# Two layers of windowed attention on eight cores: value products behind later heads, x added by VectorE, one scatter for pad maxima and sums

### Which function is being tuned?

```python
def layer(x):                       # x: (8, 16, 16, 192)
    xn = layer_norm(x, n1_w, n1_b)
    win = windows(pad(xn), 14)      # padding rows and columns are zeros
    q, k, v = split_heads(win @ qkv_w + qkv_b)          # 12 heads x 16
    attn = (q * 16 ** -0.5) @ k.T
    attn = attn + rel_h(q)[:, :, :, :, None] + rel_w(q)[:, :, :, None, :]
    out = softmax(attn) @ v
    x = x + unwindow(out @ proj_w + proj_b)
    h = gelu(layer_norm(x, n2_w, n2_b) @ fc1_w + fc1_b)
    return x + (h @ fc2_w + fc2_b)
out = layer1(layer0(x))
```

### Which lines change?

- On TensorE, the ninth head's scores by key come before the first quad's value products, the twelfth head's before the second quad's. The last quad's value products are issued in one group instead of three heads and then one.
- VectorE writes x + bias directly into the PSUM halves where the projection accumulates (before: GpSimd computed the sum in SBUF, and four products with the identity brought it in).
- Pad maxima and pad sums lie in one tile and are scattered by one set of products, after the third pair of scores by query; one ScalarE copy takes both out.
- The bias products (v's bias through the projection) come after the second pad transposes, and ScalarE's copy of them after the pads' exponentials. The MLP's bias rows come before the transposes of the second normalisation.
- The fillers change in number: 1 to 3 ahead of the second pad transposes; 6 to 5 and 2 (first and second layer) ahead of the scores; 1 to 0 between the scores; 8 to 5 after the projection.

```diff
-FILL_FIRST, FILL_START, FILL_PADS, FILL_STACK, FILL_QUERY, FILL_NORM, FILL_SPLIT = 5, 2, 1, 6, 1, 8, 1
+FILL_FIRST, FILL_START, FILL_PADS, FILL_NORM, FILL_SPLIT = 5, 2, 3, 8, 1
+FILL_STACK, FILL_MLP = (5, 2), 5
...
-            def pads_out(l, j):
-
-                act.wait_ge(s_scat, 2 * l + j + 1)
-                act.activation(pad_t[:, j, :, :], scattered[j], ACT.Copy).then_inc(s_padt, 1)
+            def pads_out(l):
+                act.wait_ge(s_scat, l + 1)
+                act.activation(pad_t[:, :, :, :].rearrange("p j a h -> p a j h"), scattered, ACT.Copy).then_inc(s_padt, 1)
...
-                proj_bias_out(l)
                 pads_exp(l)
                 pads_exp2(l)
-                pads_out(l, 0)
-                pads_out(l, 1)
+                proj_bias_out(l)
+                pads_out(l)
...
+            def add_x(l):
+                dve.wait_ge(s_rmax, PAIRS * (l + 1))
+                dve.wait_ge(s_pb, l + 1)
+                dve.wait_ge(s_xc, l)
+                dve.tensor_tensor(both_summed, (x0, x1)[l][:, :, :], proj_bias[:, :].unsqueeze(1).broadcast_to([P, TILES, D]),
+                                  ALU.add).then_inc(s_xpb, 1)
...
                 pad_sums(l)
+                add_x(l)
                 for g in range(QUADS):
...
-            def projection_start(l):
-
-                pe.wait_ge(s_xpb, l + 1)
-                pe.wait_ge(s_rmax, PAIRS * (l + 1))
-                for a in range(TILES):
-                    pe.matmul(summed[a][:, 0:D], ident[:, :], x_pb[:, a, :], start=True, stop=False)
-
             def projection(l, g):
+                if g == 0:
+
+                    pe.wait_ge(s_xpb, l + 1)
                 pe.wait_ge(s_att, QUADS * l + g + 1)
...
             def fc2_start(l):
 
                 for a in range(TILES):
+                    pe.wait_ge(n_xw[1], TILES * l + a + 1)
                     pe.matmul(summed[a][:, 0:D], ones[0:1, :], row_vectors[l][0:1, R_FC2 - first_row[l], :], start=False, stop=False, skip_group_check=True)
...
                 pads_transposes(l, 0)
-                v_bias_projected(l)
 
                 pe.wait_ge(s_klo, GROUPS * (l + 1))
                 fill(FILL_PADS, H)
                 pads_transposes(l, 1)
-                fill(FILL_STACK, H)
+                v_bias_projected(l)
+                fill(FILL_STACK[l], H)
                 by_query(l, 0)
                 by_query(l, 1)
-                scatter(l, 0)
-                fill(FILL_QUERY, H)
                 by_query(l, 2)
-                scatter(l, 1)
+                scatter(l)
                 by_query(l, 3)
...
                 by_key(l, 7)
+                by_key(l, 8)
                 times_v(l, 0)
-                by_key(l, 8)
                 by_key(l, 9)
                 fold_pad_sums(l)
                 by_key(l, 10)
+                by_key(l, 11)
                 times_v(l, 1)
-                by_key(l, 11)
-                times_v(l, 2, 0, QUAD - 1)
-                times_v(l, 2, QUAD - 1, QUAD)
-                projection_start(l)
+                times_v(l, 2)
                 projection(l, 0)
                 projection(l, 1)
                 projection(l, 2)
-                fill(FILL_NORM, H)
+                fill(FILL_MLP, H)
+                fc2_start(l)
                 norm_transposes(1, l)
-                fc2_start(l)
```

More of the change, by code:

```diff
@@ L122, in build @@
         x1 = sb("x1", [P, TILES, D])
-        proj_bias, x_pb = sb("proj_bias", [P, D]), sb("x_pb", [P, TILES, D])
+        proj_bias = sb("proj_bias", [P, D])
         result = sb("result", [P, TILES, D])
@@ L144, in build @@
         pad_top0 = sb("pad_top0", [PADT, HEADS])
-        pack_max, pack_sum = sb("pack_max", [64, HEADS]), sb("pack_sum", [64, HEADS])
+        pack = sb("pack", [64, 2, HEADS])
+        pack_max, pack_sum = pack[:, 0, :], pack[:, 1, :]
         pad_t = sb("pad_t", [P, 2, TILES, HEADS])
@@ L168, in build @@
         q_banks, k_banks, rel_banks, v_bank = (E, F), (G, H), (C, DD), A
-        pad_banks, scatter_banks = (B, E), (F, H)
-        pair_scores, key_banks, tops_banks, av_banks = (AB, CD), (E, F, E, F, A, E, F, A, E, F, A, E), (G, G, C), (H, G, F)
-        bias_bank, fold_bank, summed = G, B, (C, DD)
+        pad_banks, scatter_bank = (B, E), F
+        pair_scores, key_banks, tops_banks, av_banks = (AB, CD), (E, F, E, F, A, E, F, A, E, F, A, E), (G, G, G), (H, G, F)
+        bias_bank, fold_bank, summed = G, B, (C[:, TOK:], DD[:, TOK:])
+        both_summed = CD[:, :].rearrange("p (t c) -> p t c", t=TILES)[:, :, TOK:TOK + D]
         norm1_spread = [bank[:, 0:D] for bank in (C, DD)]
@@ L174, in build @@
         pads = [bank[0:PADT, 0:2 * GR].rearrange("p (x k h) -> p x k h", x=GROUPS, h=GH) for bank in pad_banks]
-        pads_qb = scatter_banks[0][0:PADT, 0:HEADS]
-        scattered = [bank[:, TOK:TOK + TILES * HEADS].rearrange("p (a h) -> p a h", h=HEADS) for bank in scatter_banks]
+        pads_qb = scatter_bank[0:PADT, 0:HEADS]
+        scattered = scatter_bank[:, TOK:TOK + 2 * TILES * HEADS].rearrange("p (a j h) -> p a j h", j=2, h=HEADS)
         tops_t = [bank[0:P, 0:TOK] for bank in tops_banks]
@@ L307, in make_constants @@
                 pool.memset(v_ones[:, :, :, HD + 1:VW], 0.0).then_inc(s_set, 1)
-                pool.memset(pack_max[:, :], NEG).then_inc(s_set, 1)
-                pool.memset(pack_sum[:, :], 0.0).then_inc(s_set, 1)
+                pool.memset(pack_max, NEG).then_inc(s_set, 1)
+                pool.memset(pack_sum, 0.0).then_inc(s_set, 1)
                 for g in range(QUADS):
@@ L407, in top_parts @@
                 pool.tensor_tensor(lo.bitcast(F32R), top[:, :, heads], hi, ALU.subtract).then_inc(s_parts[g], 1)
[L409 to L413, removed]
             for l in range(LAYERS):
@@ L429, in _ @@
                 pads_weigh(l)
-                add_proj_bias(l)
                 top_parts(l, 0)
@@ L700, in tops @@
                 hi, lo = neg_top[g][:, :, 0:QUAD], neg_top[g][:, :, TOP_LO:TOP_LO + QUAD]
-                dve.wait_ge(s_padt, 2 * l + 1)
+                dve.wait_ge(s_padt, l + 1)
                 dve.wait_ge(s_rmax, PAIRS * l + 2 * (g + 1))
@@ L720, in pad_sums @@
                 dve.wait_ge(s_pfac, l + 1)
-                dve.wait_ge(s_padt, 2 * (l + 1))
+                dve.wait_ge(s_padt, l + 1)
                 dve.tensor_tensor(pad_sum[:, :, :], pad_arg[:, :, :], pad_t[:, 1, :, :], ALU.mult).then_inc(s_padsum, 1)
@@ L878, in pads_transposes, with scatter @@
                 last.then_inc(s_ptr, 1)
[L880 to L886, removed]
+            def scatter(l):
+                pe.wait_ge(s_pt0, l + 1)
+                pe.wait_ge(s_ptot, l + 1)
+                pe.wait_ge(s_misc, 16)
                 for a in range(TILES):
-                    last = pe.matmul(scattered[j][:, a, :], onehot[:, a * P:(a + 1) * P], (pack_max, pack_sum)[j][0:SPREAD, :],
+                    last = pe.matmul(scattered[:, a, :, :], onehot[:, a * P:(a + 1) * P], pack[0:SPREAD, :, :],
                                      start=True, stop=True)
@@ L925, in by_key @@
                 elif h == 1:
-                    pe.wait_ge(s_padt, 2 * l + 1)
+                    pe.wait_ge(s_padt, l + 1)
                 else:
@@ L946, in times_v @@
                 if g == 1:
-                    pe.wait_ge(s_negt, QUADS * l + 2)
+                    pe.wait_ge(s_negt, QUADS * (l + 1))
                 for c, at, count in ((1, NEAR, TOK), (0, 0, NEAR)):
@@ L983, in projection @@
                     last = pe.matmul(summed[a][:, 0:D], att[g][:, a * P:(a + 1) * P], wp[l][:, g, :],
-                                     start=False, stop=(g == QUADS - 1))
+                                     start=False, stop=(g == QUADS - 1), skip_group_check=True)
                     if g == QUADS - 1:
```

### What did one profiled run look like?

The page is one execution under the profiler, slowest core; times in us unless marked ns, Lnnn a source line. Parts: engine busy times, 40 slices in busy tenths (PEclk is TensorE's granted clock), DMA queues, the critical chain, the costliest instruction groups (busy, mean ns, idle before and its releaser), DMA issues.

```text
span 103.7 us, 1911 instructions; the slowest of 8 cores (101.9 to 103.7 us)
## 1 busy us (share of the span) xinstructions
PE 95.5 (92%) x705; PEld 75.3 (73%) x705; DVE 60.6 (58%) x159; ACT 43.1 (42%) x94; POOL 29.2 (28%) x62
## 2 busy tenths in 40 slices
PE   6797999989999999989997899989999999989990
PEld 2446999747798758569982799837698667749980
DVE  2444352569994798679636652548995477662010
ACT  0719461431279554026452282431249546023411
POOL 7459952235160000279302012227110000020000
PEclk9999999999999999999999999999999999999999
DMA  1970479538998996000000029940000000000002
GB/s 48 213 194 14 126 216 265 159 95 252 252 183 211 124 391 232 6 0 0 6 0 3 0 77 281 238 131 0 0 0 0 0 6 0 0 3 0 0 0 76
DMA packets 6785, 9.86 MB, mean 95 GB/s; under 512 B 934, under 2 KB 4439, under 8 KB 6776
## 3 DMA queue, kind: packets, MB, share of 16 engines
q1 hardware_dynamic: 6342, 9.51, 33.9%
q10 hardware_dynamic: 434, 0.24, 1.1%
HBM read 5.76 MB, written 0.20 MB: 57 GB/s over the span
## 4 chain that ended last, share of the span: by engine, by line
issue 32%; PE 31%; DVE 12%; POOL 9%; DMA 9%; ACT 2%; SPq 2%; POOLq 1%; DVEq 0%
PE bank_cd L864 9%; DVE row_max L693 8%; DMA qkv_in<-in_qkv_w 5%; PE bank_cd L1010 4%; PE bank_g L795 4%; DMA q_stack<-rel_lo 3%; PE bank_ab L795 3%; PE bank_e L795 3%; POOL w_hi L342 3%; PE bank_h L795 2%; PE bank_f L795 2%; POOL rel_heads L317 2%; PE bank_h L801 2%; DVE xn L624 2%; PE bank_ab L906 1%
## 5 line engine op out<-in xcount | busy, mean ns | idle before, releaser
L801 PE MATMUL bank_h<-blank 128*128 128x512 bf16 x49 | 14.6, 421 | 1.0 <-DVE blank L745 1.0
L303 POOL TENSOR_TENSOR norm_rstd<-norm_var,minus_half 128x2 f32<-128x2 f32 x4 | 2.8, 700 | 31.9 <-DVE norm_var L611 31.9
L801 PEld LDWEIGHTS bank_h<-blank 128*128 128x128 bf16 x49 | 5.0, 104 | 5.8 <-issue 1.4
L1010 PE MATMUL bank_cd<-w,hid 128*128 128x192 f32 x48 | 8.8, 326 | 0.0
L528 ACT ACTIVATE probs<-bank_e 128x480 f32<-128x480 f32 x10 | 5.7, 571 | 6.7 <-PE bank_e L939 6.7
L464 ACT ACTIVATE xn_hi<-bank_ab 128x256 fp32r<-128x256 f32 x8 | 2.8, 381 | 13.0 <-PE bank_ab L809 13.0
L1010 PEld LDWEIGHTS bank_cd<-w,hid 128*128 128x128 f32 x48 | 7.7, 190 | 0.0
L693 DVE TENSOR_REDUCE row_max<-bank_ab 128x4 f32<-128x1024 f32 x6 | 7.3, 1220 | 0.6 <-PE bank_ab L906 0.6
L693 DVE TENSOR_REDUCE row_max<-bank_cd 128x4 f32<-128x1024 f32 x6 | 7.3, 1212 | 0.0
L658 DVE TENSOR_TENSOR rel_lo<-bank_cd,rel_hi 84x512 fp32r<-84x512 f32 x4 | 2.7, 686 | 6.7 <-ACT rel_hi L493 6.7
L935 PE MATMUL bank_e<-q_stack,k_stack 128*128 128x224 f32 (+1 forms) x20 | 5.5, 297 | 0.0
(11 more groups left out here) (208 smaller groups left out, 253.3 us busy)
## 6 DMA issues: line engine op xcount, KB each, us to landing
w_in<-in_fc_w SPq DMA_DIRECT2D x2, 768.0 KB, 8.4
qkv_in<-in_qkv_w SPq DMA_DIRECT2D x6, 192.0 KB, 7.0
w<-in_fc_w SPq DMA_DIRECT2D x2, 576.0 KB, 10.0
q_stack<-q_hi SPq DMA_DIRECT2D x4, 192.0 KB, 2.8
k_stack<-k_hi SPq DMA_DIRECT2D x4, 192.0 KB, 3.3
q_stack<-rel_hi SPq DMA_DIRECT2D x4, 168.0 KB
q_stack<-rel_lo SPq DMA_DIRECT2D x4, 168.0 KB
wp<-in_proj_w SPq DMA_DIRECT2D x2, 288.0 KB, 5.9
```

Source lines behind the costliest of these rows:

```text
L303: pool.tensor_tensor(norm_rstd[i][:, :], norm_var[i][:, :], minus_half[:, :], ALU.pow).then_inc(n_rstd[i], 1)
L801: pe.matmul(bank[:, :], blank[:, :], blank[:, 0:1].broadcast_to([P, 512]), start=True, stop=True)
L1010: last = pe.matmul(summed[a][:, 0:D], hid[:, m, a * P:(a + 1) * P], w2[l][:, m, :], start=False, stop=(m == MC - 1), skip_group_check=True)
```

### How fast was the old version?

| | us |
|---|---|
| median of 3 runs | 108.52 (106.86 to 109.11) |
| profiled execution, its own time | 105.45 |
| span of its slowest core (all: 101.9 to 103.7) | 103.7 |
| TensorE matmul busy | 95.5 (92%) |
| VectorE busy | 60.6 (58%) |
| ScalarE busy | 43.1 (42%) |
| GpSimd busy | 29.2 (28%) |
| fillers (49 products of 512 columns) | 14.6, 421 ns each |
| MLP bias rows in the chain, second layer | 92.52, 0.84 long |

### Faster or slower?

The edit cost 2.3% of the run time.

| | before | changed |
|---|---|---|
| median of 6 runs, us | 108.34 (106.86 to 109.11) | 108.75 (108.19 to 109.60) |
| ratio, undisturbed runs | 1 | 1.0227 (95%: 1.0145 to 1.0309) |
| profiled execution, us | 105.45 | 108.86 |
| spans of the cores, us | 101.9 to 103.7 | 104.0 to 107.1 |

The change made the kernel slower by 2.3%; the interval starts at 1.45%, so that it is slower is clear, and whether by more than 2% is not.

What follows compares the result with a forecast made beforehand. The prediction took a relay between TensorE and VectorE as the bound. First layer +0.4+0.25-0.3 and second +0.25-0.3 gave about +0.3 us; allowing for run scatter, it forecast 108.3 us, range 106.5 to 109.6.

Steps and rivals of the forecast that it cites:

- the strongest way to slower: Both attentions: fewer fillers and new waits of about 1 us lower the granted clock, giving 111 us; slower by over 2%: 0.07.
- the row of the granted clock: Profile row of TensorE's clock level by slice, read as 9 in every slice for the kernel before.
- One scatter instead of two: Scores by query: the first maxima wait for the merged scatter's copy, about 0.25 us more in each layer.
- The second quad's value products behind the twelfth head's scores: Value products: second quad's VectorE turn begins near 85.4 instead of 84.59; the last ends near 88.8 against 88.57.
- the early last products: The last quad's value products, about a microsecond earlier and unsplit, claimed only to queue behind VectorE.
- VectorE's added sum of x: Before the projection: about 0.5 us on VectorE, fitting a wait in the second layer, roughly filling one in the first.
- both delays: Merged scatter and later second quad's value products, with VectorE's sum: together +0.25 us per layer.
- The bias products and five fillers ahead of the first layer's scores: First layer's scores by query: TensorE comes about 0.4 us late, despite transposes 0.5 us earlier.
- its room of 0.33 us: TensorE's idle time for the stacked rows before the first layer's first scores, in the kernel before.
- The MLP's bias rows ahead of the transposes: Second normalisation: bias rows move off the chain, -0.3 us per layer.

### Why was the prediction wrong?

**The measured outcome.** The change was forecast to stay within 2% (108.3 us); it was 2.3% slower, ratio 1.0227 (1.0145 to 1.0309), at a median of 108.75 us. That 108.3 and 108.75 us lie close is luck: the sum held nothing for the clock, which cost the slowest core 5.2 us, and the kernel before loses clock as well in some of its runs, so that the medians hide it. The main cause is TensorE's clock. The change takes nine of 49 fillers (products on a blank tile that only keep TensorE busy), the scatter between the scores and x's identity products from TensorE and leaves it waiting instead; its granted clock then fell to 0.50 for 3 to 7 us, one to three times on every core, in the scores and in the MLPs. With 19 fillers put into the changed kernel's waits and nothing else altered, no core fell at those places in the profiled execution and the kernel took 106.25 us, ratio 0.9896 (0.9812 to 0.9980). Conversely, the kernel before with only the lower counts of fillers took 113.13 us, ratio 1.057 (1.0438 to 1.0702).

**The step that failed** is the weight given to the clock: its term in the sum was nothing, and it cost the slowest core 5.2 us. The prediction named it as the strongest way to slower, with the right mechanism (fewer fillers and new waits of about 1 us in both attentions) but with 0.07 for slower by over 2%. The one figure it set beside this was the row of the granted clock, 9 in every slice. That row was one execution of one core, and no sign of room: of the kernel before's core spans, 69 of 208 had a mean clock under 0.995 over all runs beside the experiments, so it stood at the edge already; of the changed kernel's, 47 of 48. Also, the places named were half of it: the MLPs after the projections fell too, not the attentions alone, eight falls of 16. A short fall (3 to 4 us) costs about 1.5 us on its core and a long one (7 us) 2.3 us, so that the slowest core, with one long and two short, lost 5.2 us. The price given for this way, 111 us, was too high for this kernel, as most cores fall once or twice and not at all four places; with all four, in the kernel before with the lower counts, it came to 113.13 us.

In the words of the Trainium skill (TensorE: Matmul & The Clock Gate, Part 1, "What's actually happening"), "activity releases the throttle": the array has a half rate and a full rate, and idleness brings the half rate back. The kept traces agree, with 0.50 and 1.00 as their only two levels, and with falls that fillers take away. The same page ("A second HAM failure mode: psum-queue depth-cycling") describes another kernel in which short idle spells between groups of products come so often that the rate changes back and forth. Here too no single wait was long: 0.73 and 0.84 us around the first scores on the slowest core, 0.66 us ahead of the last projection.

**The order of the work, at full clock.** The sum said about +0.3 us for both layers together; the traces show about -0.4 (-0.3 to -0.4 by core).

- One scatter instead of two: +0.25 us per layer was forecast for the first combined maxima, since their copy now carries the sums too. They came 0.28 us later in the second layer (3.61 against 3.33 us after the first scores). Right.
- The second quad's value products behind the twelfth head's scores: forecast was that its turn on VectorE starts about 0.8 us later and the third quad's queues behind it, so that the early last products gain nothing. Measured 0.92 us later, and the last turned quad 0.21 us later. Right.
- VectorE's added sum of x was forecast to take about 0.5 us and fit a wait. It took 0.56 us (128x384); in the second layer the next turn still waited 0.64 us for TensorE behind it, and in the first the last turned quad came no later than in the second.
- What became of both delays at the second normalisation's statistics was mis-sized: forecast +0.25 us per layer, measured +0.06 and +0.12 on the same core. The last turned quad was 0.15 and 0.21 us late, and from its turn to the statistics it took 0.68 us where it had taken 0.78; what saved that 0.1 us was not tested.
- The bias products and five fillers ahead of the first layer's scores were forecast to make TensorE 0.4 us late. It wasn't: on five of the eight cores it still waited 0.45 to 0.93 us for the stacked rows, and the first scores began at 21.9 us on average of the cores where they had begun at 22.2. The forecast read its room of 0.33 us from one core, and that was the smallest of the kernel before's eight waits there (0.33 to 1.70 us). This term was 0, and its sign had decided the sum.
- The MLP's bias rows ahead of the transposes: forecast -0.3 us per layer, measured -0.3 (8.23 against 8.53 us for the first layer's MLP; in the second layer 11.2 against 11.5 us to the end, read with the clock held by fillers). Right.

**Why the medians look alike.** The kernel before has runs in which some core falls as well, and those reach 109 us, while others take under 107; the changed kernel's six runs all took over 108 us. The kernel before with more fillers of its own (107.01 us, 28 of 32 core spans at full clock) and the new order with fillers (106.25 us) were not run on the same chip, so what the order itself gains in whole runs stays open; the traces give 0.3 to 0.4 us.

### What carries over to other kernels?

A product on a blank tile, or a cheap product that could go elsewhere, may be what holds TensorE's clock: when a change takes work from TensorE ahead of a wait, ask what it leaves the engine doing there, and put a filler into each new wait before judging the order. Read the granted clock of all cores over several runs, not the slice row of one, before calling it safe; on eight cores the time is that of the slowest, here a core with three falls. And read a wait on all cores before building a term on it: the one read here was the smallest of eight. Judge a reordering on cores or stretches at equal clock, or a gain of 0.4 us hides behind a loss of 5.

### What did the runs show of the hardware?

- Counts of fillers work sharply: 13 fewer of 49 in an otherwise unaltered kernel took falls at four places from 0 to 32 on eight cores, and the ratio to 1.057, though the result needs none of the fillers' work.
- The same program at the same place falls on one core and not on its neighbour: in the profiled execution of the changed kernel five cores fell in the first layer's scores, three in the second's, and four in each MLP.
- One long wait alone does not do it: core 2 of the kernel before waited 1.70 us ahead of the first layer's scores, the longest wait of any core there, and kept its clock at 1.00 through them.
- The four products of a pair of scores took 0.75 us at full clock and 1.22 at half: less than double. A fall of about 7 us in the scores cost 2.3 us; VectorE's maxima lie on the chain there too, which would fit, but was not tested.
- Taken off TensorE, adding x costs VectorE 0.56 us for 128x384 written to PSUM, where GpSimd took 0.99 us for the same sum into SBUF.
